# Attention scores and maximum searches in 64-row halves of the array, with finer dense pieces and a new rule for the order

## The chip, the cores and the metric

One NeuronCore of a Trainium2 chip. The metric is the time of the whole launch in device microseconds (us), the median of several runs.

## The reference, cut to what matters

Two transformer layers, each with self-attention, cross-attention and an MLP, over 2048 tokens of width 256; the context of the cross-attention of the first layer has 1601 tokens. Sixteen heads of 16 features, everything in float32:

```python
scores = jnp.einsum('bhqd,bhkd->bhqk', qh, kh) / jnp.sqrt(jnp.float32(DK))   # DK = 16, H = 16
w = jax.nn.softmax(scores, axis=-1)
ctx = jnp.einsum('bhqk,bhkd->bhqd', w, vh)
```

The four attentions are numbered a = 0 (2048 keys), 1 (1601 keys), 2 and 3 (the batch of two: each query block sees 1024 keys).

## The kernel before, in words

**Work.** A *unit* is one attention `a`, one block of 512 queries `b` and one group `g` of four heads: 64 units. A unit walks over its keys in *steps* of 128 keys; all units together have 720 steps. To reach float32 accuracy with bf16 products, each query and each key is split into three bf16 parts (tuples `Q_PARTS`, `K_PARTS`, lines 30 and 31), and six part products of 16 rows each are stacked into one contraction of 96 rows. Three more rows carry the negated row maximum (also in three parts) against ones, so that the exponential needs no further input.

Three kinds of pieces make up an attention on TensorE:
- **S** (line 788): scores of one step and two heads, two matmuls of 99 rows by 512 queries into two of the four score banks. There are 1440. ScalarE takes the exponential of both in one instruction (line 955).
- **F** (line 802), a *search* or find: one matmul of 96 rows, 128 queries by 512 keys, into one of three search banks. There are 2880 F pieces. VectorE reduces each bank to its maximum (line 1034). A unit's searches must all be over, and its maxima split, turned (**FLIP**, line 830) and laid beside its queries by a DMA of ScalarE's queue (**LAY**, line 968), before its first S. So the searches of unit v run beside the scores of unit v-1.
- **W** (line 821): weights times values of one step, four float32 matmuls with 17 output columns each, in four 32-column groups of the array. There are 720.

**Dense** pieces do the rest: TR (transposes of a normalized block, line 839), QK (projections, 853), V (870), OP (output projection, 884), FC1 and FC2 (MLP, 896 and 907), all float32 at full array width. A projection is split into three parts by ScalarE (lines 999 and 1001), VectorE (1078, 1082) and GpSimd (1230), stored to DRAM (STORE, line 1278) and loaded again by head (LOADK, LOADQ, line 1237; six DMAs each).

**The order** of all pieces is written by a planner, class `Order` (line 105), before the kernel is built. It keeps a model of each engine's time and picks the next piece in `lay_out` (line 499). Before the change, S and F compete by the backlog of ScalarE and of VectorE; while the smaller backlog is under 1 us they go first, then a dense piece that is over 3 us late, then W, then other dense pieces. Every engine then runs its part of the plan in order, and semaphores hold it back: an F waits on TensorE until its search bank is free (`take_search_bank`, line 762), an S until its score banks are (line 758), a W until the exponentials of its step are done (line 814).

## Time and profile before

| | us |
|---|---|
| median of 3 runs | 2773.45 (2772.16 to 2773.55) |
| profiled execution, its own time | 2770.55 |
| its span in the profile | 2768.7 |
| TensorE busy | 2634.4 (95%) |
| VectorE busy | 1992.4 (72%) |
| ScalarE busy | 1691.1 (61%) |

"Busy" is the time in which at least one instruction of an engine is under way. Matmuls overlap in the pipeline, so the distance from one start to the next tells more of what a matmul costs than its own duration.

### The profile page before, as it was taken

Reading aid. Unit: us, or ns where it says so; the run is one execution under the profiler, and the core shown is the slowest. Engines: PE = TensorE matmul, PEld = TensorE weight load, DVE = VectorE, ACT = ScalarE, POOL = GpSimd, SP = SyncE. Lnnn points to the kernel's source line nnn. Section 1 sums busy time; section 2 is a strip of 40 time slices with the busy share of each in tenths; the row PEclk is TensorE's granted clock in tenths of the full one; section 3 lists DMA queues with packets and bytes.
Section 4 is the critical chain, followed back from the end, with each engine's and each line's share of the span. In section 5 each row is a group of like instructions: output and inputs, shape, how many; then the busy total and the mean of one; then the engine's idle time right before and its main releaser. Section 6 shows DMA issues by size and latency. Waiting matters only on the chain. (4 is left out here: it accounts for less than half of the span.)

```text
span 2768.7 us, 38432 instructions
## 1 busy us (share of the span) xinstructions
PE 2634.4 (95%) x14012; PEld 986.9 (36%) x14012; DVE 1992.4 (72%) x3486; ACT 1691.1 (61%) x1905; POOL 374.1 (14%) x577
## 2 busy tenths in 40 slices
PE   6999999999999999999999999999999999999995
PEld 2333332232232232353343443443333332434344
DVE  5867688878878778857767766767778778675821
ACT  2255566666666766666666656666666666666661
POOL 2001110010010020201111111222121121111201
PEclk8799999999999999999999999999999999999998
DMA  5142222112112122212112212122222222111100
GB/s 157 27 134 83 69 70 64 42 43 62 45 47 58 41 69 52 48 29 64 46 34 59 49 29 81 50 87 58 74 71 56 74 58 71 50 50 47 36 17 12
DMA packets 192606, 160.05 MB, mean 58 GB/s; under 512 B 55747, under 2 KB 181283, under 8 KB 192419
## 3 DMA queue, kind: packets, MB, share of 16 engines
q1 hardware_dynamic: 191088, 155.93, 20.8%
q8 instruction: 112, 1.84, 0.3%
q10 hardware_dynamic: 1331, 1.67, 0.2%
q14 instruction: 75, 0.61, 0.1%
HBM read 120.57 MB, written 27.10 MB: 53 GB/s over the span
## 5 line engine op out<-in xcount | busy, mean ns | idle before, releaser
L1034 DVE TENSOR_REDUCE mx<-ps 128x1 f32<-128x512 f32 (+1 forms) x2880 | 1792.0, 677 | 459.4 <-PE ps L802 454.7
L955 ACT ACTIVATE E<-ps 128x1024 f32<-128x1024 f32 (+1 forms) x1440 | 1424.5, 1023 | 756.2 <-PE ps L788 736.4
L802 PE MATMUL ps<-K,Q 96*128 96x512 bf16 (+1 forms) x3072 | 949.7, 372 | 6.9 <-DVE mx L1034 4.5
L788 PE MATMUL ps<-Q,K 99*128 99x512 bf16 (+1 forms) x2880 | 867.5, 383 | 41.9 <-ACT hid L1001 28.3
L821 PE MATMUL ps<-E,V 128*17 128x512 f32 (+1 forms) x5760 | 762.8, 601 | 34.8 <-ACT E L955 30.2
L802 PEld LDWEIGHTS ps<-K,Q 96*128 96x128 bf16 x3072 | 285.6, 97 | 631.5 <-DVE mx L1034 327.0
L788 PEld LDWEIGHTS ps<-Q,K 99*128 99x128 bf16 (+1 forms) x2880 | 236.5, 98 | 660.9 <-ACT E L955 360.7
L821 PEld LDWEIGHTS ps<-E,V 128*17 128x17 f32 (+1 forms) x5760 | 96.1, 95 | 273.4 <-ACT E L955 180.9
L1211 POOL CAST mp<-nm 128x16 bf16<-128x16 f32 x64 | 16.2, 254 | 1057.1 <-DVE nm L1041 1057.1
L907 PE MATMUL ps<-ff,hid 128*128 128x256 f32 x512 | 120.2, 379 | 3.3 <-ACT hid L1013 3.3
L1230 POOL TENSOR_TENSOR parts<-hid,parts 128x512 bf16<-128x512 f32 (+1 forms) x60 | 69.7, 1180 | 381.8 <-DVE parts L1082 381.8
L896 PE MATMUL ps<-hT,ff 128*128 128x256 f32 x512 | 116.3, 384 | 1.5 <-ACT hT L985 1.5
L1224 POOL TENSOR_TENSOR aT<-aT,inverse 128x512 f32<-128x512 f32 x32 | 40.6, 1268 | 530.3 <-DMA inverse<-inverses 530.3
L896 PEld LDWEIGHTS ps<-hT,ff 128*128 128x128 f32 x512 | 97.7, 192 | 21.7 <-issue 5.1
L907 PEld LDWEIGHTS ps<-ff,hid 128*128 128x128 f32 x512 | 96.7, 189 | 22.9 <-ACT hid L1013 4.1
L999 ACT ACTIVATE parts<-ps,cols 128x512 bf16<-128x512 f32 (+1 forms) x60 | 40.5, 675 | 98.1 <-PE ps L853 98.1
L1013 ACT ACTIVATE hid<-ps,cols 128x256 f32<-128x256 f32 x128 | 50.1, 474 | 47.3 <-PE ps L896 47.2
L964 ACT ACTIVATE mrow<-ps 12x512 bf16<-12x512 f32 x64 | 37.1, 580 | 65.7 <-PE ps L830 65.7
L1174 POOL TENSOR_SCALAR h<-xs,mv,rstd 128x256 f32<-128x256 f32 x60 | 72.5, 1221 | 2.7 <-POOL rstd L1167 2.7
L1113 DVE TENSOR_TENSOR h<-ps,gate 128x256 f32<-128x256 f32 x16 | 6.8, 425 | 85.2 <-issue 46.3
L1094 DVE TENSOR_TENSOR V<-ps,rows 128x512 f32<-128x512 f32 (+1 forms) x31 | 21.1, 682 | 60.4 <-PE ps L870 60.4
L1107 DVE TENSOR_TENSOR xs<-ps,xs 128x512 f32<-128x512 f32 (+1 forms) x32 | 17.8, 558 | 57.7 <-PE ps L907 46.0
(86 smaller groups left out, 1016.1 us busy)
## 6 DMA issues: line engine op xcount, KB each, us to landing
K<-k_parts SPq DMA_DIRECT2D x1056, 64.0 KB, 2.3
Q<-q_parts SPq DMA_DIRECT2D x384, 64.0 KB, 2.3
q_parts<-parts SPq DMA_DIRECT2D x31, 384.0 KB, 3.0
k_parts<-parts SPq DMA_DIRECT2D x27, 384.0 KB, 3.0
aT<-O SPq DMA_DIRECT2D x256, 32.0 KB
inverse<-inverses SPq DMA_DIRECT2D x64, 128.0 KB
xs<-in_x SPq DMA_DIRECT2D x4, 512.0 KB, 11.0
ff<-in_ff SPq DMA_DIRECT2D x2, 1024.0 KB, 6.8
```

What stands on the lines that cost most here:

```text
L788: last = eng.matmul(ps[0:u.KW[s], sbank(n) + i, :], K[0:KQ + KM, slot, hd, at:at + u.KW[s]], Q[0:KQ + KM, v % N_QUERIES, hd, :], start=Tru ...
L802: last = eng.matmul(ps[:, rbank(n), i * u.KBW[kb]:(i + 1) * u.KBW[kb]], Q[0:KQ, v % N_QUERIES, hd, qt * P:(qt + 1) * P], K[0:KQ, qn % N_QU ...
L821: last = eng.matmul(ps[32 * hd:32 * hd + DK + 1, 4, :], V[u.a % 2][0:u.KW[s], tt, u.g * HG + hd, :], E[0:u.KW[s], (u.base + s) % N_EXP, hd ...
L896: last = eng.matmul(ps[:, sbank(n) + part, f % 2 * 256:f % 2 * 256 + 256], ff1[:, kc, f * P:(f + 1) * P], hT[:, kc, hf * 256:hf * 256 + 25 ...
L907: last = eng.matmul(ps[:, rbank(n), 0:D], hid[:, f, t * P:(t + 1) * P], ff2[:, f, :], start=(f == 0), stop=(f == FC - 1))
L955: eng.activation(E[0:u.KW[s], gs % N_EXP, 2 * p:2 * p + 2, :], ps[0:u.KW[s], sbank(n):sbank(n) + 2, :], ACT.Exp, scale=SCALE).then_inc(s_s ...
L999: eng.activation(part_of(i, 0, nt), ps[:, sbank(n) + c, 0:nt], ACT.Identity, bias=cols[:, col + c:col + c + 1])
L1013: last = eng.activation(hid[:, f, :], ps[:, sbank(n) + f % 4 // 2, f % 2 * 256:f % 2 * 256 + 256], func, bias=cols[:, fcol + f:fcol + f + 1])
L1034: eng.tensor_reduce(to, of, AX.X, ALU.max).then_inc(s_rfree, 1)
L1174: eng.tensor_scalar(h[:, t, :], src[:, t0 + t, :], mv[:, a + t, 0:1], rstd[:, a + t:a + t + 1], ALU.subtract, ALU.mult).then_inc(s_h, 1)
L1224: eng.tensor_tensor(aT[:, c, :], aT[:, c, :], inverse[:, :], ALU.mult).then_inc(s_att, 1)
L1230: eng.tensor_tensor(part_of(i, 2, nt), rest(i)[:, 0:nt], part_of(i, 1, nt), ALU.subtract).then_inc(s_p3, 1)
```

## The change

**Halves of the array.** The six products are laid out anew. Queries and keys of one head now use two stacks: part 0 has 64 rows (query parts 0, 1, 0, 1 against key parts 0, 1, 1, 0), part 1 has 32 rows (query parts 2, 0 against key parts 0, 2) and the three rows of the maximum. Two of the four heads live in partitions 0 to 63 (half 0), two in 64 to 127 (half 1). A score is two accumulating matmuls of 64 and 35 rows; a search uses part 0 alone: one matmul of 64 rows. An S piece now carries up to two searches, which are put between its matmuls in the other half.

**Finer dense pieces.** QK, FC1, FC2 are cut into four pieces, TR into two, V and OP into pieces of one 128-token tile; each is half as long as before.

**The order.** After a W or a dense piece an S (or, without one, searches alone) goes next if it can; after an S a W or a dense piece. A W is taken only when two steps are waiting for it, or no S can go. Searches may be put between the pieces of an open FC2, and AHEAD and LEAD let them run further ahead.

**Others.** The first part of a projection is made by VectorE (a cast, in `SPLIT`) and no longer by ScalarE; a STORE has eight DMAs of 128 KB in place of two of 384 KB; LAY and SPREAD have two DMAs in place of one; V, OP are evicted in pieces of 256 columns.

```diff
-Q_PARTS = (0, 0, 0, 1, 1, 2)
-K_PARTS = (0, 1, 2, 0, 1, 0)
-KQ = len(Q_PARTS) * DK
+Q_STORED, Q_FIRST = (0, 1, 2, 0), (0, 0, 2)
+K_STORED, K_FIRST = (0, 1, 0, 2), (0, 1, 2)
...
-AHEAD = 4
-LEAD = 0.5
+AHEAD = 6
+LEAD = 2
...
+S_LATE = 0.1
+FIT = (0.1, 0.8)
+PAIR = 0.3
...
     def scores(self, t):
         u, s = self.steps[self.step]
-        self.put("S", u.n, s, self.pair)
-        self.pe = max(self.pe, t) + ON_PE["S"]
+        t = max(self.pe, t) + self.to_mode("row")
+        finds, end = [], t + ON_PE["S"]
+        for n in range(2):
+            f = self.next_find(n)
+            if f is None or f > t + FIT[n]:
+                break
+            finds.append((self.find[0], self.find[1] + n))
+            t = max(t, f) if n == 0 else max(t, f - ON_PE["S"])
+            end = t + ON_PE["S"] + 0.215
+        self.put("S", u.n, s, self.pair, tuple(finds))
...
+            s_ok = s is not None and s <= now + S_LATE
+            f_ok = f is not None and f <= now + FIT[0]
+            w_ok = w is not None and w <= now + SWITCH and (len(self.waiting) > 1 or s is None)
+            d_ok = d and d[0] <= now
+            if d_ok and d[3] < 0:
                 self.dense(*d[:3])
+            elif s_ok and (self.long_last or not (w_ok or d_ok)):
+                self.scores(s)
+                self.long_last = False
+            elif f_ok and (self.long_last or not (w_ok or d_ok)):
+                self.finds(f)
+                self.long_last = False
+            elif w_ok and (len(self.waiting) > 1 or not d_ok):
+                self.products(w, *which)
+                self.long_last = True
+            elif d_ok:
                 self.dense(*d[:3])
+                self.long_last = True
...
+            def score(v, s, p, half, part, n):
+                u, p0 = UNITS[v], P // 2 * half
+                slot, at, rows_ = QUARTER[v, s // 4] % N_QUARTERS, s % 4 * P, 2 * DK + KM if part else P // 2
+                return eng.matmul(ps[0:u.KW[s], sbank(n) + half, :], K[p0:p0 + rows_, slot, part, p, at:at + u.KW[s]],
+                                  Q[p0:p0 + rows_, v % N_QUERIES, part, p, :], start=(part == 0), stop=(part == 1))
...
+                take_search_bank(("F", v, k))
+                for i, qt in enumerate(tiles):
+                    last = eng.matmul(ps[:, bank, i * u.KBW[kb]:(i + 1) * u.KBW[kb]],
+                                      Q[p0:p0 + P // 2, v % N_QUERIES, 0, hd // 2, qt * P:(qt + 1) * P],
+                                      K[p0:p0 + P // 2, qn % N_QUARTERS, 0, hd // 2, 0:u.KBW[kb]], start=True, stop=True)
...
+                    x = 1 - search_half(*finds[0]) if finds else 0
+                    if not finds:
+                        score(v, s, p, 0, 0, n)
+                        score(v, s, p, 1, 0, n)
+                        score(v, s, p, 0, 1, n)
+                        last = score(v, s, p, 1, 1, n)
+                    else:
+                        score(v, s, p, x, 0, n)
+                        search(*finds[0])
+                        score(v, s, p, x, 1, n)
+                        score(v, s, p, 1 - x, 0, n)
+                        if len(finds) == 2:
+                            search(*finds[1])
+                        last = score(v, s, p, 1 - x, 1, n)
...
                 elif kind == "LAY":
...
-                    eng.dma_start(Q[KQ:KQ + KM, v % N_QUERIES, :, :], mrow[0:KM * HG, :])\
-                        .then_inc(s_laid, 16)
+                    for half in range(2):
+                        p0 = P // 2 * half + 2 * DK
+                        eng.dma_start(Q[p0:p0 + KM, v % N_QUERIES, 1, :, :], mrow[2 * KM * half:2 * KM * (half + 1), :]).then_inc(s_laid, 16)
...
-                            eng.activation(part_of(i, 0, nt), ps[:, sbank(n) + c, 0:nt], ACT.Identity,
-                                           bias=cols[:, col + c:col + c + 1])
...
                     for i in (job, job + 1):
+                        eng.tensor_copy(part_of(i, 0, nt), rest(i)[:, 0:nt]).then_inc(s_p1, 1)
+                    for i in (job, job + 1):
+                        eng.wait_ge(s_p1, i + 1)
...
-                        eng.dma_start(dst[2 * c:2 * c + 2].rearrange("j f r t -> (j f) r t")[:, :, b * BLK:b * BLK + nt],
-                                      all_parts(i, nt)).then_inc(s_stored[place(i)[0]], 16)
+                        for r, n in enumerate(Q_STORED if which == "q" else K_STORED):
+                            eng.dma_start(dst[c, :, :, :, r, :, b * BLK:b * BLK + nt].rearrange("a j h f t -> (a j h) f t"),
+                                          part_of(i, n, nt)).then_inc(s_stored[place(i)[0]], 16)
```

## Rows read from the trace of the kernel before

**Rows 1.** The page's head: span, busy time by engine, and its 40 slices.

```profile
span 2768.7 us, 38432 instructions
...
PE 2634.4 (95%) x14012; PEld 986.9 (36%) x14012; DVE 1992.4 (72%) x3486; ACT 1691.1 (61%) x1905; POOL 374.1 (14%) x577
...
PE   6999999999999999999999999999999999999995
...
DVE  5867688878878778857767766767778778675821
ACT  2255566666666766666666656666666666666661
...
PEclk8799999999999999999999999999999999999998
```

**Rows 2.** Groups by line, whole span: busy us, mean ns, idle before.

```profile
L1034 DVE TENSOR_REDUCE mx<-ps 128x1 f32<-128x512 f32 (+1 forms) x2880 | 1792.0, 677 | 459.4 <-PE ps L802 454.7
L955 ACT ACTIVATE E<-ps 128x1024 f32<-128x1024 f32 (+1 forms) x1440 | 1424.5, 1023 | 756.2 <-PE ps L788 736.4 <-ACT mrow L964 13.0 <-issue 1.3
L802 PE MATMUL ps<-K,Q 96*128 96x512 bf16 (+1 forms) x3072 | 949.7, 372 | 6.9 <-DVE mx L1034 4.5
L788 PE MATMUL ps<-Q,K 99*128 99x512 bf16 (+1 forms) x2880 | 867.5, 383 | 41.9 <-ACT hid L1001 28.3 <-ACT hid L1013 11.7 <-ACT E L955 1.5
```

**Rows 3.** TensorE in order of time, window 1290:1310; start us, us.

```profile
1293.55 0.38 PE L802 MATMUL ps<-K,Q 96*128 96x512 bf16 x1
1293.95 1.05 PE L821 MATMUL ps<-E,V 128*17 128x512 f32 x8
1294.94 0.39 PE L802 MATMUL ps<-K,Q 96*128 96x512 bf16 x1
1295.17 0.60 PE L788 MATMUL ps<-Q,K 99*128 99x512 bf16 x2
1295.60 0.91 PE L802 MATMUL ps<-K,Q 96*128 96x512 bf16 x3
1296.34 0.60 PE L788 MATMUL ps<-Q,K 99*128 99x512 bf16 x2
1296.78 0.38 PE L802 MATMUL ps<-K,Q 96*128 96x512 bf16 x1
1297.09 1.05 PE L821 MATMUL ps<-E,V 128*17 128x512 f32 x8
```

**Rows 4.** TensorE in order of time, window 1797:1799.9.

```profile
1797.17 0.60 PE L802 MATMUL ps<-K,Q 96*128 96x512 bf16 x2
1797.61 1.89 PE L907 MATMUL ps<-ff,hid 128*128 128x256 f32 x8
1799.33 0.60 PE L788 MATMUL ps<-Q,K 99*128 99x512 bf16 x2
```

**Rows 5.** Windows, all engines: PE, PEld, DVE, ACT, POOL busy, clock, DMA.

```profile
400.00:600.00 200.00, 195.40 (x1071) 58.52 (x1070) 165.25 (x276) 132.98 (x142) 18.16 (x31) 1.00 0.18 50
...
1200.00:1400.00 200.00, 195.92 (x1092) 80.67 (x1091) 140.09 (x250) 127.35 (x145) 29.09 (x40) 0.99 0.19 47
```

**Rows 6.** The same windows for line L955 alone.

```profile
400.00:600.00 200.00, 125.12 (x128) 1.00 0.18 50
...
1200.00:1400.00 200.00, 106.50 (x107) 0.99 0.19 47
```

**Rows 7.** All engines in order of time, window 700:712.

```profile
702.14 0.31 PEld L788 LDWEIGHTS ps<-Q,K 99*128 99x128 bf16 x2
...
702.35 0.60 PE L788 MATMUL ps<-Q,K 99*128 99x512 bf16 x2
...
707.37 0.22 PEld L830 LDWEIGHTS ps<-identb,mp 128*128 128x128 bf16 x4 [0.85 <-issue]
707.38 0.40 PE L830 MATMUL ps<-identb,mp 128*128 128x128 bf16 x4
...
708.49 0.73 ACTq L968 DMA_DIRECT2D Q<-mrow  x1
...
710.34 1.05 PE L821 MATMUL ps<-E,V 128*17 128x512 f32 x8 [0.74 <-ACT E L955]
```

**Rows 8.** Groups by line that the split, values and output touch.

```profile
L1001 ACT ACTIVATE hid<-ps,cols 128x512 f32<-128x512 f32 (+1 forms) x60 | 40.5, 675 | 0.0
...
L1082 DVE CAST parts<-hid 128x512 bf16<-128x512 f32 (+1 forms) x60 | 22.3, 412 | 0.0
...
L1113 DVE TENSOR_TENSOR hid<-ps,gate 128x512 f32<-128x512 f32 x16 | 11.1, 692 | 21.9 <-PE ps L884 12.7 <-issue 9.3
...
L1113 DVE TENSOR_TENSOR h<-ps,gate 128x256 f32<-128x256 f32 x16 | 6.8, 425 | 85.2 <-issue 46.3 <-PE ps L907 38.9
```

**Rows 9.** All engines in order of time, window 60:112.

```profile
59.65 30.57 DVE L1034 TENSOR_REDUCE mx<-ps 128x1 f32<-128x512 f32 x51
...
104.33 1.06 PE L788 MATMUL ps<-Q,K 99*128 99x512 bf16 x2
```

**Rows 10.** DMA issues on SyncE in time, window 20:60.

```profile
27.45 1.65 SPq L1278 DMA_DIRECT2D k_parts<-parts  x2
```

More of the change, by code:

```diff
@@ L250, in project @@
         for c in range(KC):
-            t = yield t, ("QK", a, which, b, c), 0
+            for kc in range(KC):
+                t = yield t, ("QK", a, which, b, c, kc), 0
         self.unstored += 1
@@ L341, in after_block @@
             yield from self.project(t, 3, "k", b)
[L342 to L343 removed]
+            for i in range(TB):
+                yield from self.values(t, 3, TB * b + i)
         else:
@@ L360, in next_scores @@
     def next_scores(self):
-        if self.step == len(self.steps) or (self.open and self.open[0] in ("QK", "FC1")):
+        if self.step == len(self.steps) or (self.open and self.open[0] != "FC2"):
             return None
@@ L377, in valued, with next_find @@
         return self.values_done
-    def next_find(self):
+    def next_find(self, ahead=0):
         v, k = self.find
-        if v == NU or (self.open and self.open[0] == "FC2"):
+        if v < NU and ahead:
+            k += ahead
+            if k >= UNITS[v].NA:
+                return None
+        if v == NU:
             return None
@@ L800, in _ @@
-                    take_search_bank(n)
-                    for i, qt in enumerate(tiles):
-                        last = eng.matmul(ps[:, rbank(n), i * u.KBW[kb]:(i + 1) * u.KBW[kb]],
-                                          Q[0:KQ, v % N_QUERIES, hd, qt * P:(qt + 1) * P],
-                                          K[0:KQ, qn % N_QUARTERS, hd, 0:u.KBW[kb]], start=True, stop=True)
-                    last.then_inc(s_rfull, 1)
+                    if not piece[3]:
+                        search(piece[1], piece[2])
@@ L872, in _ @@
+                    take_search_bank(piece)
+                    wt, nt = (wq, wcq, wq, wcq)[a], value_keys(a, tt)
+                    src = value_source(a, tt, nt)
+                    for kc in range(KC):
+                        last = eng.matmul(ps[0:nt, rbank(piece), 0:D], src(kc), wt[:, kc, 2 * D:3 * D], start=(kc == 0), stop=(kc == KC - 1))
                     last.then_inc(s_rfull, 1)
                 elif kind == "OP":
-                    _, st_, b, j = piece
-                    n = r_no[piece]
+                    _, st_, b, t = piece
@@ L886, in _ @@
+                    for kc in range(KC):
+                        last = eng.matmul(ps[:, rbank(piece), 0:D], aT[:, kc, t * P:(t + 1) * P], wt[:, kc, :],
+                                          start=(kc == 0), stop=(kc == KC - 1))
                     last.then_inc(s_rfull, 1)
                 elif kind == "FC1":
-                    _, st_, b, hf, i, part = piece
-                    n = s_no[piece[:5]]
-                    if part == 0:
+                    _, st_, b, hf, i, j = piece
+                    n, f = s_no[piece[:-1]], 4 * i + j
@@ L899, in _ @@
+                    if j == PARTS["FC1"] - 1:
                         last.then_inc(s_sfull, 1)
                 elif kind == "FC2":
-                    _, st_, b, hf, t, part = piece
-                    n = r_no[piece[:-1]]
-                    if part == 0:
+                    _, st_, b, hf, t, j = piece
+                    if j == 0:
                         eng.wait_ge(s_sfree, s_no["FC1", st_, b, hf, 1] + 1)
-                        take_search_bank(n)
-                    for f in range(part * FC // 2, (part + 1) * FC // 2):
-                        last = eng.matmul(ps[:, rbank(n), 0:D], hid[:, f, t * P:(t + 1) * P], ff2[:, f, :],
+                        take_search_bank(piece[:-1])
@@ L908, in _ @@
+                    for f in (2 * j, 2 * j + 1):
+                        last = eng.matmul(ps[:, rbank(piece[:-1]), 0:D], hid[:, f, t * P:(t + 1) * P], ff2[:, f, :],
                                           start=(f == 0), stop=(f == FC - 1))
-                    if part == 1:
+                    if j == PARTS["FC2"] - 1:
                         last.then_inc(s_rfull, 1)
                 elif kind == "MV":
-                    n = r_no[piece]
                     eng.wait_ge(s_ld["ada"], 16 * 6)
```

400 lines of the change are left out of this document (198 added, 202 removed).

## The prediction

> **What bounds the kernel now.** I read the head of the page first. TensorE is busy 95% of the span, VectorE 72%, ScalarE 61%, and the slices show TensorE at 9 tenths or more from the third on, at a granted clock of 9 tenths, the upper of its two levels (2.4 GHz); only the first and last slices are lower [rows 1]. The reader is to see that no slice belongs to another engine, though VectorE has slices of 8. Busy time overlaps, so next come the starts on TensorE in order of time. Two score matmuls start at 1296.34 and the next search at 1296.78: 0.22 us a matmul, and the same for searches [rows 3]. A search at 1296.78 is followed by a W at 1297.09 (0.31, so 0.09 more than 0.22), and the W at 1293.95 by a search at 1294.94 (0.99) [rows 3]. A float32 matmul of 256 columns takes (1799.33 - 1797.61) / 4 = 0.43, so one of 512 columns 0.86 by estimate [rows 4]; the four of a W run side by side in column groups in those same 0.86 and pay 0.13 more behind them. Hence a round trip out of the full array and back costs 0.09 + 0.13 = 0.22. A dense piece between scores pays nothing: 1797.17 to 1797.61 for two searches is again 0.22 each, and no gap opens on the way back [rows 4].
>
> So one step costs TensorE 4 score matmuls and 4 searches (8 x 0.22 = 1.76) and one W (0.99 + 0.09 = 1.08): 2.84. The groups by line count 2880 score matmuls (1440 pieces), 2880 reductions and 1440 exponentials of 1.02 us mean [rows 2]. The windows say what it takes in truth. From 400 to 600 there are 128 exponentials, 64 steps, so 3.12 us a step; from 1200 to 1400 107, so 3.74 [rows 6]. The rest, 0.28 and 0.90, is dense work and stalls. I conclude that TensorE's work is the bound, and that stalls are a small part: for instance W starts 0.40 behind the last search at 1293.55, not 0.31, since it waits for the exponential [rows 3]. VectorE is the next one: 165.25 of 200 us from 400 to 600, that is 2.58 a step, and 140.09 from 1200 to 1400 [rows 5].
>
> **The change, part by part.** The sum is made against the profiled execution (2770.6 us, span 2768.7); the median of the runs is 2.9 above it.
>
> 1. *Halves.* An S piece with two searches has six half-array matmuls, three in each half. If the halves run side by side it takes 3 x 0.22 = 0.66 in place of 4 x 0.22 = 0.88. A bare S stays at 0.44 (four in two slots), and a pair of searches alone takes 0.22. Whatever the mixture, a step falls from 8 to 6 slots: 0.44 x 720 = 317 us. The searches of the start lie on VectorE: 51 reductions in 30.57 us, 0.60 each, before the first scores at 104.33 [rows 9]; some 70 of them gain nothing, 70 x 0.11 = 8. Net **-309**. No row shows two row halves at once. The nearest is W, whose four column groups do overlap [rows 3, 4]; I take full overlap. The other end is none: 12 slots a step, +0.88 x 720 = +634.
> 2. *Weights.* Each score now needs two weight loads. Before, loads of 0.10 us hide behind matmuls of the same rows at a pitch of 0.22 and the FLIP shows four loads in 0.22 [rows 7]. Two in 0.22 fit: **0**.
> 3. *Changes of mode.* Scores and searches now use halves, dense pieces the full array, so a dense piece between two S pieces may pay the round trip that only W pays now. The new order puts nearly every dense piece between two S pieces or searches. By the code there are 128 QK, 128 FC1, 128 FC2, 64 OP, 61 V, 48 TR and 64 FLIP, 621 in all, some 560 behind the first scores. I take three in four with both neighbours in halves (the others stand next to a W or to each other): 420 x 0.22 = **+90**. Lower end 0, if only column groups cost; upper end 560 x (0.22 + 0.09) = 174, with the dearest gap of 0.40 before a W [rows 3].
>    The Trainium skill, TensorEngine Tiling (Array Packing), section Tiling Modes, says that changing the mode, not just the tile, drains the engine. By that rule the +90 would stand and the lower end would go; the W of this trace agrees with it.
> 4. *Unpaired searches.* An S with one search takes 0.66 too, so a lone search wastes 0.11. Searches go singly when the second bank comes free too late. I take 300 of 2880: **+33** (0 to 100).
> 5. *VectorE.* It gains 64 casts of 0.41 (26 us), and evictions of 256 columns at 0.425 in place of 0.69 for 512: 63 pairs x 0.16 = 10 [rows 8]. That is +0.05 a step. From 400 to 600 TensorE would want 3.12 - 0.44 + 0.05 = 2.73 and VectorE 2.63, 96% of it. It can't be that full with three banks between them: I add 0.12 to the 256 steps of attention 0, **+30** (0 to 60). In the stretches with an MLP it wants 140.09 / 53.5 + 0.05 = 2.67 of some 3.5 and hides.
> 6. *The new rule.* W now waits until two steps are ready, so it no longer starts behind its own exponential. The 0.09 seen in most steps [rows 3] would be 65 over 720; with some stalls of another kind in return I take **-40** (-100 to +60).
> 7. *ScalarE.* It drops 64 activations of 0.68, 43 us [rows 8], which hid. LAY issues a second DMA, 0.73 more in which no exponential starts; the W behind such a FLIP was 0.74 late already [rows 7]. A third of 64 x 0.73 shows: **+15** (0 to 47).
> 8. *SyncE.* 64 half projections are stored by four DMAs, not one, and SPREAD has 64 more. Two stores took 1.65 us to issue [rows 10]. In mid-kernel the queue has slack and keys are loaded quarters ahead, so nothing; at the start the first stores stand ahead of the first loads: **+4**. The stored bytes grow from 384 to 512 KB a job, under a DMA share of 0.18 [rows 5]. Finer pieces cost nothing in themselves. The tail behind the last scores is as long as before.
>
> Sum: -309 + 90 + 33 + 30 - 40 + 15 + 4 = **-177**. 2770.6 - 177 + 2.9 = 2596 us.
>
> **The rivals.**
> *A. Mode changes cost little, or stalls vanish.* For it: a drain hides when the queue behind it is full. Against it: W pays 0.22 in every step [rows 3]. Without the 90 it is 2506. 14%.
> *B. TensorE waits inside S.* A search that waits for its bank now stands ahead of the second score product, so VectorE's lateness delays the exponential and through it the next S and W. For it: VectorE at 96% early on, and 2.58 a step already [rows 5, 6]. Against: the planner leaves a search out if the bank is late. At 0.14 a step more it is +100: 2696. 15%.
> *C. The halves don't overlap fully; the kernel gets slower.* One mechanism: both halves write full-height results to two banks at once, and moving data come in two streams; no row of before does that. Its price is the slot time of a pair. The slots cost 8 x 0.22 x 720 = 1267 now; all other items add 132, the start 8, and 720 x 6 = 4320 slots must not cost more than the rest: from (1267 - 132 - 8) / 4320 = 0.26 a slot on the change loses. With 0.44 (no overlap) it is 2596 + 4320 x 0.22 = 3546; with 0.30, 2596 + 4320 x 0.08 = 2942. Against: columns overlap fully. 8%.
> *D. Weight loads come into sight.* A load into the half that is computing would have to wait for it: three loads an S piece, 1440 x 3 x 0.10 = 432, so 3028. Against: loads of the same rows hide today [rows 7]. 3%.
>    The Trainium skill, TensorE: Matmul & The Clock Gate, Part 3, says that weight loads overlap matmuls under way only when their row group differs; this is the rule that speaks against the change. This trace does not agree with it.
> *E. It moves nothing:* the plan puts few searches beside scores because VectorE's banks are never free in time, and what remains is eaten by item 3. For it: only three search banks. 3%, near 2770.
>
> **How the numbers follow.** The forecast, -177 with its own bounds (2540 to 2680), has 57%, A 14%, B 15%, C 8%, D 3%, E 3%. The likeliest gives 2596. The range takes in A down to 2480 and B up to 2730; outside are C, D, E and some of A's edge, together under 20%. About 0.2% (5 us) is what a measurement of this kernel can tell from no change. Faster: forecast, A and B, 86%; same: E, 3%; slower: C and D, 11%.
>
> **What would show it.** Right: in an S piece with two searches six matmuls start within some 0.45 us, in pairs 0.22 apart, and the next piece comes 0.66 behind the first, plus the round trip. From 400 to 600 there are some 140 exponentials, not 128, with VectorE near 93%; in the stretches with an MLP some 115, not 107. The gap before and behind a dense piece that stands between S pieces shows about 0.1 on each side. W's wait for exponentials is smaller. Wrong: starts in an S piece 0.22 apart one by one (C), loads standing in the gaps between matmuls (D), long waits of the search loads for the maximum reduction (B), or dense pieces without a gap (A). A clock below 9 tenths in the middle slices would upset every term alike.

## The result, and the profile after

The kernel after takes 2687.85 us (median of 4 runs, 2686.51 to 2691.36), the one before 2772.8 on the same chip: ratio 0.9698 (95% interval 0.9682 to 0.9715), or -85 us. The forecast was -177, that is 2596. The time lies outside the bounds that the forecast gave itself (2540 to 2680), and inside the wide range (2480 to 2730) only in the part that was opened for rival B. The sign and the overlap of the halves held; the size did not, for less than half of it came.

The head of the page after, to be held against [rows 1]:

```profile
span 2689.5 us, 44675 instructions
...
PE 2528.8 (94%) x16892; PEld 827.7 (31%) x16892; DVE 2016.4 (75%) x3628; ACT 1684.8 (63%) x1869; POOL 377.4 (14%) x577
...
PE   5999999999999999999999999998999999999995
...
DVE  5878889999999888668568558567876799575711
...
PEclk8789999999999999999999999999999899999998
```

TensorE is still the full engine: between the first slice and the last only one slice is an 8. VectorE is up from 72% to 75% with 9s in several slices, and in the clock line two 9s have turned to 8s, the third slice and one behind the middle. Mean granted clock: 0.968, it was 0.981.

The groups by line that answer to [rows 2] (L1101 reductions, L1023 exponentials, L846 searches, L896 W):

```profile
L1101 DVE TENSOR_REDUCE mx<-ps 128x1 f32<-128x512 f32 (+1 forms) x2880 | 1788.3, 677 | 289.0 <-PE ps L846 274.8
L1023 ACT ACTIVATE E<-ps 128x1024 f32<-128x1024 f32 (+1 forms) x1440 | 1420.1, 1022 | 557.7 <-PE ps L830 538.9 <-issue 14.2 <-PE ps L905 0.8
...
L846 PE MATMUL ps<-K,Q 64*128 64x512 bf16 (+1 forms) x3072 | 973.1, 375 | 39.7 <-DVE mx L1101 27.2 <-DMA Q<-q_parts 8.0 <-DVE hid L1179 0.2
L896 PE MATMUL ps<-E,V 128*17 128x512 f32 (+1 forms) x5760 | 764.1, 602 | 27.4 <-ACT E L1023 21.5 <-ACT O L1044 5.3
```

Reductions and exponentials have the mean they had (677 and 1022 ns), so no engine's own work changed. VectorE's idle time before a reduction fell from 459.4 to 289.0 us: the searches reach it sooner.

One step of attention 0, TensorE in order of time (start us, us), against [rows 3]:

```profile
692.51 1.05 PE L896 MATMUL ps<-E,V 128*17 128x512 f32 x8
693.50 0.39 PE L830 MATMUL ps<-Q,K 64*128 64x512 bf16 x1
693.50 0.39 PE L846 MATMUL ps<-K,Q 64*128 64x512 bf16 x1
693.72 0.60 PE L830 MATMUL ps<-Q,K 35*128 35x512 bf16 x3
...
694.16 0.38 PE L846 MATMUL ps<-K,Q 64*128 64x512 bf16 x1
694.38 0.38 PE L830 MATMUL ps<-Q,K 35*128 35x512 bf16 x2
694.68 0.39 PE L846 MATMUL ps<-K,Q 64*128 64x512 bf16 x1
...
695.00 1.05 PE L896 MATMUL ps<-E,V 128*17 128x512 f32 x8
```

A score and a search start in the same hundredth (693.50), the next ones 0.22 behind, and the weight loads show in no gap. From W to W it is 2.49 us where before it was 2.84 without a wait. The reader is also to see 694.38 to 694.68: 0.30, not 0.22. The last search of the step waits 0.08 for its bank. Four reductions of such a stretch take 2.48 us (the row at 442.93 further down): in this step VectorE has become the bound.

Dense pieces, against [rows 4]:

```profile
1299.93 1.13 PE L974 MATMUL ps<-ff,hid 128*128 128x256 f32 x4
1301.00 0.39 PE L846 MATMUL ps<-K,Q 64*128 64x512 bf16 x2
1301.32 1.13 PE L974 MATMUL ps<-ff,hid 128*128 128x256 f32 x4
```

The weight loads (PEld) of these FC2 pieces, in after and then in before:

```profile
1301.32 0.73 PEld L974 LDWEIGHTS ps<-ff,hid 128*128 128x128 f32 x4 [0.23 <-issue]
```

```profile
1797.39 1.70 PEld L907 LDWEIGHTS ps<-ff,hid 128*128 128x128 f32 x8
```

A float32 matmul of 256 columns is two records of 0.216, so four records take 0.86; the next search comes 1.07 behind the first of them. Two searches side by side take 0.22; FC2 comes 0.32 behind them. So a dense piece between row halves costs 0.10 on the way in and 0.20 more until the next piece starts, 0.30 in all, where in [rows 4] it cost nothing. The 0.20 has two parts of 0.10: the change back, and a float32 weight load at the start of the piece that nothing hides any more. In before the loads of an FC2 begin at 1797.39, 0.22 ahead of its first matmul (1797.61); in after they begin together with it (1301.32), and the distance from the first FC2 record to the second is 0.32 where all others are 0.216. This is so all through the trace. Of 407 float32 pieces that follow a half matmul at the upper clock, 393 start 0.31 to 0.32 behind it; of the 291 with 256 columns, 290 have 0.32 to the second record, and 79 of 81 with 512 columns have 0.53 in place of 0.43. Only the transposes lose less (0.05), and a FLIP has no such load.

All engines by window, and line L1023 alone, against [rows 5, 6]:

```profile
400.00:600.00 200.00, 192.38 (x1446) 52.10 (x1446) 183.71 (x314) 143.53 (x155) 22.35 (x35) 1.00 0.22 61
1200.00:1400.00 200.00, 193.18 (x1296) 67.45 (x1292) 140.44 (x257) 129.05 (x144) 29.06 (x40) 0.98 0.20 50
```

```profile
400.00:600.00 200.00, 133.30 (x138) 1.00 0.22 61
1200.00:1400.00 200.00, 108.32 (x108) 0.98 0.20 50
```

Attention 0 went from 128 to 138 exponentials in 200 us. The stretch with an MLP went from 107 to 108: there nothing was won, although it has the same halves. The starts in that stretch say where it went: the halves save 88 slots of 0.217, 19 us, and TensorE goes 49 times from half matmuls to the full array and 51 times back, 50 x 0.30 = 15 us. TensorE is busy less there (193.18, it was 195.92), so waits came on top.

**The account.** TensorE's starts, from the first S to the last, give it. From each piece to the next, subtract what the piece takes where nothing waits (0.217 a slot, 0.86 a W, 0.216 a dense record of 256 columns) and 0.09 to 0.13 for a change of mode; what is left in stretches at the lower of the two clock levels is the clock's, the rest are waits and the first weight loads that stick out.

| us | work, with mode changes | lost to the clock | the rest | sum |
|---|---|---|---|---|
| before | 2421.7 | 10.8 | 163.2 | 2595.7 |
| after | 2245.4 | 34.1 | 234.8 | 2514.3 |
| e1 pairs | 2215.2 | 40.0 | 239.3 | 2494.5 |
| e2 tables | 2245.3 | 21.6 | 210.9 | 2477.8 |
| e3 six DMAs | 2245.6 | 97.1 | 343.1 | 2685.8 |
| e4 W at once | 2282.4 | 60.9 | 396.8 | 2740.2 |
| e5 apart | 2315.6 | 106.3 | 270.4 | 2692.3 |
| e6 order within S | 2249.2 | 35.6 | 283.9 | 2568.7 |
| e7 LAY on SyncE | 2245.4 | 48.3 | 230.8 | 2524.5 |
| e9 = e2 + pairs | 2211.8 | 27.8 | 221.1 | 2460.7 |
| e18 = e9 + FLIP time | 2211.5 | 17.2 | 177.8 | 2406.4 |
| e15 = e18 + dense time | 2209.9 | 14.3 | 172.9 | 2397.1 |

The work fell by 176 us, near the -309 + 33 + 90 = -186 of the forecast. But 95 us came back: 23 to the clock, 72 in the rest, of which at most 47 (470 dense pieces x 0.10; rather 40, by the smaller price of FLIPs and transposes) are first weight loads.

### The profile page after: what moved, and what is told of

Same layout as the page of the kernel before. It is cut to its first block and busy times, and to the rows that moved or that the text cites. A ratio compares the mean times of both kernels' runs of the same rounds, so it can differ in the third digit from the quotient of the medians.

```text
span 2689.5 us, 44675 instructions
## 1 busy us (share of the span) xinstructions
PE 2528.8 (94%) x16892; PEld 827.7 (31%) x16892; DVE 2016.4 (75%) x3628; ACT 1684.8 (63%) x1869; POOL 377.4 (14%) x577
## 5 line engine op out<-in xcount | busy, mean ns | idle before, releaser
L1101 DVE TENSOR_REDUCE mx<-ps 128x1 f32<-128x512 f32 (+1 forms) x2880 | 1788.3, 677 | 289.0 <-PE ps L846 274.8
L1023 ACT ACTIVATE E<-ps 128x1024 f32<-128x1024 f32 (+1 forms) x1440 | 1420.1, 1022 | 557.7 <-PE ps L830 538.9
L830 PE MATMUL ps<-Q,K 64*128 64x512 bf16 (+2 forms) x5760 | 1079.8, 382 | 38.1 <-ACT E L1023 18.4
L846 PE MATMUL ps<-K,Q 64*128 64x512 bf16 (+1 forms) x3072 | 973.1, 375 | 39.7 <-DVE mx L1101 27.2
L896 PE MATMUL ps<-E,V 128*17 128x512 f32 (+1 forms) x5760 | 764.1, 602 | 27.4 <-ACT E L1023 21.5
L830 PEld LDWEIGHTS ps<-Q,K 64*128 64x128 bf16 (+2 forms) x5760 | 299.8, 95 | 821.9 <-ACT E L1023 390.0
L846 PEld LDWEIGHTS ps<-K,Q 64*128 64x128 bf16 x3072 | 257.3, 94 | 467.1 <-DVE mx L1101 330.3
L896 PEld LDWEIGHTS ps<-E,V 128*17 128x17 f32 (+1 forms) x5760 | 96.0, 95 | 272.0 <-issue 192.6
L964 PE MATMUL ps<-hT,ff 128*128 128x256 f32 x512 | 147.6, 424 | 1.5 <-ACT hT L1054 1.5
L974 PE MATMUL ps<-ff,hid 128*128 128x256 f32 x512 | 139.8, 401 | 3.3 <-ACT hid L1080 3.3
L1068 ACT ACTIVATE hid<-ps,cols 128x512 f32<-128x512 f32 (+1 forms) x60 | 37.8, 672 | 142.0 <-PE ps L928 134.1
L974 PEld LDWEIGHTS ps<-ff,hid 128*128 128x128 f32 x512 | 88.2, 189 | 54.8 <-issue 41.4
L1173 DVE TENSOR_TENSOR xs<-ps,xs 128x256 f32<-128x256 f32 x48 | 20.4, 424 | 109.8 <-PE ps L974 99.3
```

The costliest lines, as they stand in the source:

```text
L830: return eng.matmul(ps[0:u.KW[s], sbank(n) + half, :], K[p0:p0 + rows_, slot, part, p, at:at + u.KW[s]], Q[p0:p0 + rows_, v % N_QUERIES, p ...
L846: last = eng.matmul(ps[:, bank, i * u.KBW[kb]:(i + 1) * u.KBW[kb]], Q[p0:p0 + P // 2, v % N_QUERIES, 0, hd // 2, qt * P:(qt + 1) * P], K[p ...
L896: last = eng.matmul(ps[32 * hd:32 * hd + DK + 1, 4, :], V[u.a % 2][0:u.KW[s], tt, head(u.g, hd), :], E[0:u.KW[s], (u.base + s) % N_EXP, hd ...
L964: last = eng.matmul(ps[:, sbank(n) + j // 2, j % 2 * 256:j % 2 * 256 + 256], ff1[:, kc, f * P:(f + 1) * P], hT[:, kc, hf * 256:hf * 256 + ...
L974: last = eng.matmul(ps[:, rbank(piece[:-1]), 0:D], hid[:, f, t * P:(t + 1) * P], ff2[:, f, :], start=(f == 0), stop=(f == FC - 1))
L1023: eng.activation(E[0:u.KW[s], gs % N_EXP, 2 * p:2 * p + 2, :], ps[0:u.KW[s], sbank(n):sbank(n) + 2, :], ACT.Exp, scale=SCALE).then_inc(s_s ...
```

## The experiments

All in three rounds beside the kernel before; differences are against the 2687.9 of after where nothing else is said. An interval is about 0.0015 of a ratio on each side, so under 5 us nothing is told apart.

### The halves themselves: e5, e6

e5: no searches inside an S; they stand alone beside it.

```diff
-        for n in range(2):
-            f = self.next_find(n)
-            if f is None or f > t + FIT[n]:
-                break
-            finds.append((self.find[0], self.find[1] + n))
...
+                f = self.next_find()
+                if f is not None and f <= self.pe + 0.02 + FIT[0]:
+                    self.finds(f)
```

> Half-array matmuls as in the change, but no search stands inside an S piece: an S has its four half matmuls in two slots, and searches follow it alone, in pairs of both halves. A step has the same six slots, if the pairs form. If overlap of the halves alone carries the gain: within 30 us of 2688. If searches beside scores are needed, because three banks let no pair form: a lone search wastes 0.11, up to 2880 x 0.11 = 310 us, and waits come on top: 2750 to 3000.

Measured: 2862.56 (1.0326, 1.0309 to 1.0343), +175, slower than before. Of it 70 are work (the table), 72 the clock, 36 waits. Two searches alone still run side by side when they are in opposite halves, so the work rises by little. The waits from one search to the next are 108 us, 48 in after: a likely reason is that searches beside scores are spread over time and alone come in bunches that the three search banks do not take, but no run shows that by itself.

e6: inside an S both score matmuls of one half stand in front of the search, and both of the other half behind it; the second search comes last. (The same is done for an S without searches.)

```diff
                         score(v, s, p, x, 0, n)
-                        search(*finds[0])
                         score(v, s, p, x, 1, n)
+                        search(*finds[0])
                         score(v, s, p, 1 - x, 0, n)
```

> Inside an S piece both score matmuls of a half stand behind each other, so that fewer matmuls have a partner in the other half: four slots in place of three with two searches, three in place of two without. All pieces and their order are the same. If overlap of the halves is what the change lives on, +0.22 us for each of 1440 pieces less what waits absorb: +250 to +312, so 2940 to 3000. If TensorE's slots are not the bound: under +100.

Measured: 2746.15 (0.9908, 0.9893 to 0.9923), +58, where 250 to 312 had been expected of it. Its step shows why:

```profile
692.41 1.05 PE L896 MATMUL ps<-E,V 128*17 128x512 f32 x8
693.39 0.39 PE L830 MATMUL ps<-Q,K 64*128 64x512 bf16 x1
693.40 0.39 PE L846 MATMUL ps<-K,Q 64*128 64x512 bf16 x1
693.62 0.38 PE L830 MATMUL ps<-Q,K 35*128 35x512 bf16 x2
693.84 0.38 PE L846 MATMUL ps<-K,Q 64*128 64x512 bf16 x1
693.84 0.59 PE L830 MATMUL ps<-Q,K 35*128 35x512 bf16 x2
694.06 0.38 PE L846 MATMUL ps<-K,Q 64*128 64x512 bf16 x1
694.27 0.60 PE L830 MATMUL ps<-Q,K 35*128 35x512 bf16 x3
694.79 0.39 PE L846 MATMUL ps<-K,Q 64*128 64x512 bf16 x1
695.11 1.05 PE L896 MATMUL ps<-E,V 128*17 128x512 f32 x8
```

The first search stands third in the program, behind two scores of the other half, and yet it starts at 693.40, 0.01 behind the first score; the second score, which shares its half with the first, starts at 693.62, together with the first score of the other half (x2). So this S still takes three slots, and the next starts at 694.06. The halves do not wait for each other in the program's order. An S without searches shows it too: in 240 of them the third matmul starts 0.01 behind the first, and the second only 0.23 behind it. The expectation had this wrong, and so e6 does not take the overlap away; 651 S pieces with two searches take the same three slots as 679 in after.

What the 58 us are is the last search. Where its bank is late, in after it and the last score wait 0.08 together and share a slot (694.68). In e6 the score has gone ahead, and the search starts alone at 694.79: 2.70 from W to W, not 2.49. In 269 pieces at the upper clock the last search starts 0.73 to 0.74 behind the first matmul, where in after 256 have search and score both at 0.51 to 0.53; 269 x 0.21 = 56. Between the first and last S e6 has 316 slots more than after by its starts (half matmuls that start within 0.1 us taken as one slot); in the table above they stand in the rest, and not in its work. That the halves overlap in full is settled by both traces.

### What a change of mode costs: e13, e14, e1

e14, the control: 317 more matmuls of 8 columns, one in the middle of each of 317 dense pieces, full height; e13: the same matmuls with 64 rows. In both, every matmul of a V, OP or FC2 starts its bank anew, so only the last product of each sum is kept (FC1 keeps its sums). The diff is e13 against e14:

```diff
             def tiny(bank):
-                eng.matmul(ps[:, bank, D:D + 8], identb[0:P, :], identb[0:P, 0:8], start=True, stop=True)
+                eng.matmul(ps[:, bank, D:D + 8], identb[0:P // 2, :], identb[0:P // 2, 0:8], start=True, stop=True)
```

> The changed kernel with one matmul of 8 columns put into the middle of 317 dense pieces (61 V, 64 OP, 128 FC2, 64 of the FC1), at the full height of the array, so that no mode changes; to make room in the bank, V, OP and FC2 leave out the sum over their parts (each part overwrites the one before). It prices the added matmul alone: 0.05 to 0.1 us each, 2704 to 2720, less what waits absorb.

> The same, with the sum left out in the same way, but the added matmul has 64 rows, so that TensorE leaves the full array and comes back in the middle of 317 dense pieces. Theory M (0.29 us a round trip: 0.10 out, 0.09 in, 0.10 for the weight load behind it): 317 x 0.29 = 92 us over the control if all of it counts; that is the evidence that the 480 round trips of the change cost some 140. If a round trip costs 0.19, as predicted: 60. If waits absorb them: under 30 over the control.

Measured: e14 2716.53 (0.9811, 0.9792 to 0.983), e13 2800.47 (1.0095, 1.0078 to 1.0112). The difference, 84 us for 317 round trips, is 0.265 each. TensorE in order of time, e14:

```profile
1312.52 0.70 PE L973 MATMUL ps<-hT,ff 128*128 128x256 f32 x2
1313.06 0.17 PE L834 MATMUL ps<-identb 128*128 128x8 bf16 x1
1313.08 0.68 PE L973 MATMUL ps<-hT,ff 128*128 128x256 f32 x2
1313.69 0.39 PE L849 MATMUL ps<-K,Q 64*128 64x512 bf16 x2
```

and e13:

```profile
1312.87 0.70 PE L973 MATMUL ps<-hT,ff 128*128 128x256 f32 x2
1313.51 0.18 PE L834 MATMUL ps<-identb 64*128 64x8 bf16 x1
1313.61 0.70 PE L973 MATMUL ps<-hT,ff 128*128 128x256 f32 x2
1314.24 0.39 PE L849 MATMUL ps<-K,Q 64*128 64x512 bf16 x2
```

From the first FC1 matmul to the search behind the piece it is 1.17 and 1.37. The 0.20 between them is the pure change in both directions; the weight load behind the small matmul sticks out in both (1313.08 to 1313.69 is 0.61, not 0.43 + 0.10). 317 x 0.20 = 63 of the 84; the mean clock is 0.966 in e14 and 0.959 in e13, and the other 21 lie there and in waits. So the price of a change there and back is not absorbed by slack, it is paid in full and a little more. The pair prices the change alone. The weight load that sticks out is priced by e14 over after: 29 us for 317 small matmuls, 0.09 each with the matmul itself. The kernel after has 455 entries into dense pieces from row halves and 490 exits behind the first scores; 470 x 0.30 = 141, where the forecast had 420 x 0.22 = 90.

e1: two dense pieces in a row where two are ready.

```diff
+            elif d_ok and d[1] and self.run == 1:
+                self.dense(*d[:3])
+                self.run = 2
```

> The planner takes a second dense piece right behind a first one where it can; nothing else is changed. By its plan the dense groups between halves fall from 455 in and 490 out to 247 and 301. Theory M (a change between halves and full array costs 0.09 in, 0.10 out, and 0.10 for the first float32 weight load that nothing hides, 0.29 in all): some 200 round trips fewer, 58 us, so about 2630, and the active time behind the first scores falls by as much. Rival G (the finer grain is what feeds ScalarE and VectorE, and coarser groups give the time back as waits): 2680 or above.

Measured: 2674.28 (0.9648, 0.9632 to 0.9664), -14, where -58 was expected. The trips fell as meant (247 in, 301 out), and the work by 30. The rest did not fall by the 20 of the first loads, it rose by 4, the clock took 6 more, and the first S came 6.6 us later, at 110.07. The trips were saved, and other losses took the place of most of it: 36 more slots, waits, the clock and a later start.

### The waits: e4, e3, e7

e4: W goes at its own readiness, not with two steps waiting, and always ahead of a dense piece; the run does not tell the two edits apart.

```diff
-            w_ok = w is not None and w <= now + SWITCH and (len(self.waiting) > 1 or s is None)
+            w_ok = w is not None and w <= now + SWITCH
...
-            elif w_ok and (len(self.waiting) > 1 or not d_ok):
+            elif w_ok:
```

> W may go as soon as its own step is ready, and goes ahead of a dense piece; the rest of the new rule stays. If waiting for two steps is worth what the prediction took (40 us and up to 100), W waits for exponentials again and the time is 2728 or more. If it is worth nothing: 2688 within 10.

Measured: 2906.82 (1.0495, 1.0477 to 1.0512), +219. By the table 37 of it are work, 27 the clock and 162 waits. TensorE's idle time before W, 27.4 in after, is 115.0 here, and 105.3 of it end with the exponential:

```profile
L896 PE MATMUL ps<-E,V 128*17 128x512 f32 (+1 forms) x5760 | 776.3, 611 | 115.0 <-ACT E L1023 105.3 <-ACT O L1044 5.3 <-issue 2.8
```

Without the rule the kernel with halves would be slower than before. Why can only be argued: eight slots a step stood between an exponential and its W in before, now six.

e3: LAY in six DMAs, not two (first diff); e7: the second of the two issued by SyncE (second diff).

```diff
+                        for m in range(KM):
+                            eng.dma_start(Q[p0 + m:p0 + m + 1, v % N_QUERIES, 1, :, :],
+                                          mrow[2 * (KM * half + m):2 * (KM * half + m + 1), :]).then_inc(s_laid, 16)
```

```diff
+                    v, p0 = piece[1], P // 2 + 2 * DK
+                    eng.wait_ge(s_sfree, s_no["FLIP", v] + 1)
+                    eng.dma_start(Q[p0:p0 + KM, v % N_QUERIES, 1, :, :], mrow[2 * KM:4 * KM, :]).then_inc(s_laid, 16)
```

> LAY has six DMAs in place of two, one for each part of the maxima and half. At 0.7 us an issue ScalarE's queue is held 64 x 4 x 0.7 = 180 us longer. If a third of an issue shows, as the prediction took it, +60 us (2748), and the change's own second DMA was worth 15 us. If issues hide: under +15. If each shows in full: +180, and the second DMA cost 45.

> The second of LAY's two DMAs goes to SyncE's queue, at LAY's place in the order, so that ScalarE issues one again. Theory L (ScalarE is held at each FLIP and the wait shows in full, 0.7 us and more each, as four more DMAs cost 177 us): -45 us or more, 2645 or less. As predicted (a third shows): -15, 2673. Rival (SyncE is behind and the maxima land later): 2688 or above, with longer waits of the first score product for the laid rows.

Measured: e3 2864.62 (1.0328, 1.0312 to 1.0344), +177; e7 2705.4 (0.9762, 0.9748 to 0.9777), +17. What ScalarE's hold behind a FLIP does can be seen in the kernel after, all engines in order of time (idle before it and what ended it in brackets):

```profile
438.69 0.40 PE L905 MATMUL ps<-identb,mp 128*128 128x128 bf16 x4
...
439.18 0.59 ACT L1032 ACTIVATE mrow<-ps 12x512 bf16<-12x512 f32 x1
...
439.80 1.51 ACTq L1038 DMA_DIRECT2D Q<-mrow  x2
...
441.42 3.97 ACT L1023 ACTIVATE E<-ps 128x1024 f32<-128x1024 f32 x4 [1.65 <-PE ps L830]
...
442.50 0.39 PE L830 MATMUL ps<-Q,K 64*128 64x512 bf16 x1 [1.02 <-ACT E L1023]
...
442.93 2.48 DVE L1101 TENSOR_REDUCE mx<-ps 128x1 f32<-128x512 f32 x4 [1.60 <-PE ps L846]
```

ScalarE copies the turned maxima (439.18) and issues two DMAs (439.80, 1.51 us for both, against 0.73 in [rows 7]); only at 441.42 comes an exponential, 1.65 idle. The S at 442.50 waits 1.02 for it, and the search that stands inside this S waits too: VectorE is idle 1.60 before 442.93. In before that search was a piece of its own and could have gone ahead; no run takes this coupling alone away. Six DMAs (6 x 0.565 - 2 x 0.726 = 1.94 more on ScalarE, 64 times: 124) give +177. With one of two on SyncE ScalarE is free sooner, but the maxima land later: TensorE's scores wait 24.6 us for the DMA of the maxima in the groups by line where they waited 4.9. So this hold is dear, and moving it away is no cure. e8, the same move on top of e2, says so again:

> Fewer table loads and one LAY DMA on ScalarE together. If both hold ScalarE on TensorE's path and add: 2653 less what the single LAY DMA saves, so about 2610 by theory L, 2638 as predicted for LAY. If the two overlap in the same stalls: over 2640.

Measured: 2665.29 (0.9616, 0.9601 to 0.963), 12 slower than e2.

### Table loads of ScalarE: e2, e11, e12

The kernel after has 57 table loads, twice the 29 of before, since an S now stands between the FC1 pieces. e2 lets no S between the first and the second half of an FC1.

```diff
-        if self.step == len(self.steps) or (self.open and self.open[0] != "FC2"):
+        if self.step == len(self.steps) or self.between or (self.open and self.open[0] != "FC2"):
...
+        if kind == "FC1":
+            self.between = piece[4] == 0
```

> No S piece between the first and the second FC1 of one half block, so that Gelu and Exp alternate less. Theory T (28 table loads for Exp and 29 for Gelu, against 14 and 15 before the change, hold ScalarE 1.28 us each and TensorE with it): about 28 loads fewer, 36 us of ScalarE, 15 to 35 us of the whole: 2655 to 2673. Rival (ScalarE has slack there): 2688 within 5 us.

Measured: 2652.91 (0.9574, 0.956 to 0.9588), -35. That looked like the loads: 28 of 1.28 us. Two more kernels take the loads away and leave the order: Identity in place of the two Gelu functions, so no load is needed and the activation's values are left out; e11 in after, e12 in before.

```diff
-                        func, fcol = (ACT.Gelu, COL["ff1_b"]) if st_ == 2 else (ACT.Gelu_apprx_tanh, COL["fc1_b"])
+                        func, fcol = (ACT.Identity, COL["ff1_b"]) if st_ == 2 else (ACT.Identity, COL["fc1_b"])
```

> The changed kernel with Identity in place of both Gelus, which leaves the nonlinearity of the two MLPs out and takes 57 table loads (1.28 us each, 73 us of ScalarE) with it; the plan is the same. If table loads stand on the path there: -60 or more, 2628 or less. If half of them hide: -36. If ScalarE has slack: -10.

> The kernel before with Identity in place of both Gelus, which leaves the same nonlinearity out and takes 29 table loads (37 us of ScalarE) with it. If a load costs the kernel before as much as the changed one, the two runs differ by the price of the 28 loads that the new rule adds: -30 here, 2742. If it hid before: -10 or less, 2762 or more.

Measured: e11 2687.0 (0.9699, 0.9683 to 0.9715), e12 2771.15 (0.9998, 0.9988 to 1.0008): nothing in either. My theory of the loads falls: 57 loads of 1.28 us, 73 us on ScalarE, hide in full. The 35 us of e2 come from the order it makes: 12 less to the clock and 24 less in the rest, 21 of these in waits from one search to the next. Why that order is better was not settled.

### The planner's own picture: e9, e10, e16, e17, e18, e15

Every queue follows the order of the plan. The plan knows no cost of a dense piece behind row halves, and gives ScalarE 0.58 us for a FLIP where by the rows above 439.18 to 441.42 is 2.2. e9 joins e2 and dense pairs (behind the first scores). Two constants are then changed: the FLIP time (first diff) and the dense time (second diff). On e9, e17 has the dense time, e18 the FLIP time, e15 both; e10 is both on e2, e16 both on after.

```diff
-ON_ACT = {"S": 0.98, "FLIP": 0.58, ...
+ON_ACT = {"S": 0.98, "FLIP": 2.0, ...
```

```diff
-        self.pe = max(self.pe, t) + length + self.to_mode("columns")
+        self.pe = max(self.pe, t) + length + (0.1 if self.mode == "row" and kind != "FLIP" else 0.0) + self.to_mode("columns")
```

> Both edits that gave time: no S between the two FC1 of a half block, and a second dense piece behind a first one, this time only behind the first scores (so that the start is not delayed, as it was by 6.6 us). If mode changes and table loads are two separate losses: 2653 less about 20, so 2633. If the coarser groups only trade mode changes for waits: 2645 to 2660.

> As the run with fewer table loads, and the planner is told two costs that the trace shows and it doesn't hold: 0.10 more for a dense piece that comes behind scores or searches, and 2.0 in place of 0.58 us of ScalarE for a FLIP with its two DMA issues. If the waits of the changed kernel come from a plan that runs ahead of the chip: 2620 to 2645. If they come from the rule itself: 2653 within 8 or above.

> The three edits that gave time, together: no S between the two FC1 of a half block, dense pieces in twos behind the first scores, and a planner that knows the dearer dense entry and the LAY issues. If they add: 2638 - 8 = 2630 or less. If the constants only mend what the pairs mend too: 2638 within 6.

> The kernel after with two constants of the planner changed: 0.10 us more for a dense piece that comes behind row halves, and 2.0 us for ScalarE's hold behind a FLIP in place of 0.58. Theory one (the plan runs ahead of the engines, so every queue waits where the plan is late, and the wrong constants alone cost what the 62 us of the best kernel came back from): 2625 to 2640. Theory two (with dense pieces that stand singly the plan has no freedom and the constants matter only once pairs are allowed): 2665 to 2688.

> The kernel with one table function per stretch and dense pairs behind the first scores (2637.7), and of the two constants only the 0.10 us for a dense piece behind row halves. If it is the dear entry that the plan did not know: near 2585 to 2600, most of the 62 us. If it is ScalarE's hold behind the FLIP: 2625 to 2638.

> The same kernel with only the 2.0 us for ScalarE's hold behind a FLIP. If the late landing of LAY's two DMAs is what the plan did not know: near 2585 to 2600; if it is the dear entry of dense pieces: 2625 to 2638. Both between (about 2605) if the two share it.

| on | neither | dense time | FLIP time | both |
|---|---|---|---|---|
| after | 2687.9 | - | - | e16 2677.3 (0.9659, 0.9645 to 0.9674) |
| e2 | 2652.9 | - | - | e10 2644.5 (0.9538, 0.9524 to 0.9552) |
| e9 | 2637.7 (0.9511, 0.9497 to 0.9525) | e17 2630.4 (0.9489, 0.9475 to 0.9503) | e18 2584.5 (0.9324, 0.9309 to 0.934) | e15 2575.5 (0.9296, 0.9282 to 0.931) |

It is the FLIP time, 53 of the 62 us; the dear entry of dense pieces gives 7 to 9, at the edge of what can be told apart. And it gives them in this plan alone: in after and e2 both constants together give 10 and 8. Who waited for the writers of the maxima (ScalarE's copy and the DMAs behind it), in after:

```profile
who waited for it (us, times):
  PEld ps L830: 26.5, 41
...
  PE ps L830: 4.9, 6
  PEld ps L964: 4.2, 4
```

and in e15 (L841 is its score line, L907 its W):

```profile
who waited for it (us, times):
  PEld ps L907: 10.2, 24
  PEld ps L841: 8.5, 10
  PEld ps L985: 1.7, 2
```

TensorE's waits there are 35.6 in after, 36.9 in e9, 20.3 in e18 and 20.4 in e15. So they give 17 of the 53; the clock gives 11, and the rest, some 27, lies in other waits (table above). A new constant changes the order of all pieces, as e2's edit did for its 35 us, and only one value was tried. That the 27 and the clock's share come from a plan that knows ScalarE's hold, and not from an order that is better for another reason, is not shown. The window 1200:1400 of e15, its exponentials:

```profile
1200.00:1400.00 200.00, 115.99 (x119) 1.00 0.21 55
```

In the stretch with an MLP there are now 119 exponentials where after had 108 and before 107, at a clock of 1.00, not 0.98. e15 beats both kernels: 2575.5 us, -7.0% against before.

## The prediction, step by step

1. **Halves and unpaired searches** (items 1 and 4): forecast -309 + 33 = -276. The work fell by 176 with 89 us of mode changes at 0.09 to 0.10 in it, so -265. Right, and the overlap is full. Counted by starts alone, the time between the first and last S has 5682 slots in before and 4495 in after, 1187 x 0.217 = 258 us. 1023 of 1440 S pieces carry two searches, 67 one.
2. **Weights**: 0, right. The Trainium skill, TensorE: Matmul & The Clock Gate, Part 3, has a load overlap a running matmul only where their row groups differ, which would have been rival D; the trace does not agree: between 693.50 and 694.38 every start is 0.22 behind the one before, though each matmul has a load of its own.
3. **Changes of mode: this is the step that failed by most.** Its form was right: the full array between halves is a change like W's, in both directions. The Trainium skill, TensorEngine Tiling (Array Packing), Tiling Modes, says that such a change drains the engine; the trace agrees, with 0.10 in and 0.10 out. The size was off twice: 0.30 a round trip, not 0.22, since the change also uncovers the next float32 weight load (0.10); and 470 trips, not 420. That is 141 by the seams, and 89 + 47 = 136 in the account, in place of 90. e13 over e14 shows that the change is paid in full, e14 over after that the load is. The prediction took its price from a W between searches, where no such load stands; its price could have been read in before, where 18 dense pieces behind a W have 0.32 or 0.53 to their second record, and those behind a search 0.22 or 0.43. In the stretch from 1200 to 1400 the trips took 15 of the 19 us that the halves saved, and 108 exponentials came where the forecast had 115.
4. **VectorE** (item 5): +30 on attention 0, forecast 140 exponentials from 400 to 600 and VectorE at 93%; measured 138 and 183.71 / 200 = 92%. What I had not said is the place: the last search of a step waits inside its S. Of 459 S pieces with two searches right before a W, 247 reach it 0.05 to 0.11 late, most of them 0.08, and all together lose some 30 us. That is rival B's mechanism at a third of its price.
5. **The new rule** (item 6): forecast -40. Waits of a W behind a bare S or a search were 49.8 in before and are 28.2: -22. The rule is needed more than it gains: e4, +219.
6. **ScalarE and LAY** (item 7): forecast +15. TensorE's waits for the writers of the maxima rose from 20.8 to 35.6, just +15, but that is not all a late S does: a search inside it is held as well, and VectorE idles (1.60 at 442.93). This coupling was not in the sum, and its price stays open: e18's 53 us have 17 in these waits, and the rest may be another effect of the new order.
7. **SyncE and the start** (item 8): forecast +4; the first S is at 103.42, it was at 104.33. Right within its size.
8. **The clock**: not in the sum, only among what would make it wrong. TensorE's idle stretches come in clusters with the new order (2106 to 2120: TensorE busy 11.04 of 14 us at a granted clock of 0.56, the lower level, 1.2 GHz, for most of it), the time between first and last S at the lower level went from 29 to 93 us, and that cost 23 more.

The misses add up: halves 11, mode changes 46, the clock 23, items 5 to 7 together 20 (the rest of the account without the first loads rose by 72 - 47 = 25, where +5 stood), less 2 outside the first and last S: 98, which is what lies between -177 and the -79 by which the span fell.

**Rivals.** A falls: e13 and e14 show trips paid in full. B was there, small by its own mechanism; that the time lies near its 2696 is chance, since other terms brought it there. C and D are settled by the starts. E did not happen, though for the stretches with an MLP it is what one sees: 107 to 108. e15 shows that the halves can give the forecast and more (2575.5 against 2596), here with fewer trips and another order of the plan.

**What stays open:** why e2's order is better by 35 us with the loads shown to be free; why FLIP's time in the plan is worth 53 with pairs and some 10 or less without; and how much of the 25 us of waits beyond the forecast (items 5 to 7) each term has, since e3, e4 and e5 price larger edits than the change made.

## What to carry to other kernels

When work in part of the array replaces work in the full array, count the seams to everything that stays full, and price each from a seam already in the trace plus the first weight load behind it. A plan written ahead is part of the kernel: when an edit changes what an operation holds (here two DMAs behind a FLIP), try its constant anew, but don't count on the gain before it ran: the same 1.42 us more gave 53 us in one plan, and some 10 or less, with the other constant, in two others. Put short work inside a long piece only where the long piece never waits for a third engine, or its wait becomes that of both.

## What the runs showed of the hardware that I had not expected

- Matmuls in opposite row halves run side by side, each pair 0.22, whatever line they come from and without waiting for each other in the program's order: a search that stands third, behind two scores of the other half, starts 0.01 us behind the first of them and 0.22 ahead of the second (e6).
- A mode change uncovers the next float32 weight load: 0.32 in place of 0.216 from the first to the second dense record, in 290 of 291 pieces with 256 columns.
- 57 table loads of 1.28 us cost nothing here (e11).
- Six small DMAs issued by ScalarE cost 0.565 us each on its queue, two cost 0.725 each.
- Clustered waits came with a lower granted clock, a second loss on top of them: 0.939 over all of e5 (0.968 in after), 72 us of its 175 by the account.
